# Expert tiles of a mixture-of-experts stage written out one behind the other, in place of a loop of turns of four

## What was changed

The loop over turns and its two written-out ends are replaced by 23 tiles in straight-line code on all five engines (the constant 24 becomes 23). Each of TensorE, ScalarE and VectorE loads all six packed words into registers once, ahead of its first tile; a word holds four expert numbers where it held six. VectorE packs with three operations in place of six. The order of work within and between tiles stays.

```diff
--- before.py
+++ after.py
@@ -16,7 +16,8 @@
 
 
 RING = 4
-MT = -(-(NT + NE - 1) // RING) * RING
+MT = NT + NE - 1
+WORDS = -(-MT // RING)
 NS = NE * NT
 BATCHES = ((0, 12), (12, 14), (14, 15), (15, 16))
 BATCH_OF_STEP = {NG: 0, NG + 2: 1, NG + 3: 2}
@@ -172,12 +173,12 @@
         chosen = sb("chosen", [P, NT, NE])
         best = sb("best", [P, 2, NT])
         tiles_of = sb("tiles_of", [P, 3, NE])
-        per_tile = sb("per_tile", [1, 1 + MT + 1])
+        per_tile = sb("per_tile", [1, WORDS * RING])
         skipped = sb("skipped", [1, MT, NE - 1])
         rows_skipped = sb("rows_skipped", [1, MT])
         row_of = sb("row_of", [1, MT], I32)
-        packed = sb("packed", [1, 2, MT // RING])
-        experts_of = sb("experts_of", [1, MT // RING], I32)
+        packed = sb("packed", [1, 2, WORDS])
+        experts_of = sb("experts_of", [1, WORDS], I32)
         slot_of = sb("slot_of", [P, NT], U32)
         empty_record = sb("empty_record", [P, REC])
         st_r = sb("st_r", [P, 6])
@@ -295,16 +296,10 @@
             if g is not None:
                 work(g, *args)
 
-        def experts_near(engine, i):
-
-            packed = engine.value_load(experts_of[0:1, bass.ds(i, 1)], min_val=0, max_val=NE ** (RING + 2) - 1)
-            return lambda r: (packed >> (3 * (r + 1))) & (NE - 1)
-
-        def tile_steps(engine, tiles):
-            tiles(0, True, False)
-            with engine.Fori(1, MT // RING - 1) as i:
-                tiles(i, False, False)
-            tiles(MT // RING - 1, False, True)
+        def experts(engine):
+
+            words = [engine.value_load(experts_of[0:1, i:i + 1], min_val=0, max_val=NE ** RING - 1) for i in range(WORDS)]
+            return lambda n: (words[n // RING] >> (3 * (n % RING))) & (NE - 1)
 
         @block.sync
         def _(sp):
@@ -349,7 +344,7 @@
             def load_slots(i, r):
                 row = sp.value_load(row_of[0:1, bass.ds(RING * i + r, 1)], min_val=0, max_val=(NS - 1) * P)
                 sp.dma_start(slot_z[:, r, :], slots[bass.ds(row, P), 0:D]).then_inc(z_loaded[r], 16)
-                if not isinstance(i, int):
+                if i > 0:
                     sp.wait_ge(rest_loaded[r], 16 * i)
                 sp.dma_start(slot_rest[:, RING * i + r, :], slots[bass.ds(row, P), D:REC]).then_inc(rest_loaded[r], 16)
 
@@ -357,15 +352,14 @@
                 sp.wait_ge(bank_filled[stage.bank("out")], stage.count("out", NG - 1) + 1)
             sp.wait_ge(rows_known, 1)
             sp.wait_ge(slots_written, 16 * NT)
-            for r in range(RING):
-                load_slots(0, r)
-            with sp.Fori(1, MT // RING) as i:
-                for r in range(RING):
+            for n in range(MT):
+                i, r = divmod(n, RING)
+                if i > 0:
                     bank = E.bank(("z", r))
                     sp.wait_ge(bank_filled[bank], E.count(("z", r), i - 1) + 1)
-                    load_slots(i, r)
+                load_slots(i, r)
             for r in range(RING):
-                sp.wait_ge(tokens_written[r], 16 * (MT // RING))
+                sp.wait_ge(tokens_written[r], 16 * len(range(r, MT, RING)))
 
         @block.tensor
         def _(pe):
@@ -683,28 +677,17 @@
                               start=(c == 0), stop=(c == 3))
                 last.then_inc(filled, 1)
 
-            def tiles(i, first, last):
-
-
-                expert = experts_near(pe, i)
-                if first:
-                    e_z(i, 0)
-                for r in range(RING):
-                    if r + 1 < RING:
-                        e_z(i, r + 1)
-                    elif not last:
-                        e_z(i + 1, 0)
-                    e_up(i, r)
-                    if r > 0:
-                        e_down(i, r - 1, expert(r - 1))
-                    elif not first:
-                        e_down(i - 1, RING - 1, expert(-1))
-                if last:
-                    e_down(i, RING - 1, expert(RING - 1))
-
             pe.wait_ge(experts_known, 1)
+            expert = experts(pe)
             pe.wait_ge(e_w2_loaded, 16)
-            tile_steps(pe, tiles)
+            e_z(0, 0)
+            for n in range(MT):
+                if n + 1 < MT:
+                    e_z(*divmod(n + 1, RING))
+                e_up(*divmod(n, RING))
+                if n > 0:
+                    e_down(*divmod(n - 1, RING), expert(n - 1))
+            e_down(*divmod(MT - 1, RING), expert(MT - 1))
 
         @block.scalar
         def _(act):
@@ -865,20 +848,14 @@
                     act.wait_ge(bank_filled[bank], E.count(("z", r), i) + 1)
                 nc.scalar.activation(w1_now[:, r % 2, :], e_w1[:, expert, :], ACT.Copy).then_inc(w1_now_ready, 1)
 
-            def tiles(i, first, last):
-                expert = experts_near(act, i)
-                if first:
-                    e_first(i, 0, expert(0))
-                for r in range(RING):
-                    if r + 1 < RING:
-                        e_first(i, r + 1, expert(r + 1))
-                    elif not last:
-                        e_first(i + 1, 0, expert(RING))
-                    e_relu(i, r, expert(r))
-
             act.wait_ge(experts_known, 1)
+            expert = experts(act)
             act.wait_ge(e_w1_loaded, 16)
-            tile_steps(act, tiles)
+            e_first(0, 0, expert(0))
+            for n in range(MT):
+                if n + 1 < MT:
+                    e_first(*divmod(n + 1, RING), expert(n + 1))
+                e_relu(*divmod(n, RING), expert(n))
 
         @block.vector
         def _(dve):
@@ -1227,14 +1204,15 @@
             now(V.tensor_reduce(rows_skipped[:], skipped[:], AX.X, ALU.add))
             now(V.tensor_tensor(rows_skipped[:], rows_skipped[:], first_row[0:1, :], ALU.add))
             V.tensor_scalar(row_of[:], rows_skipped[:], float((NS - 1) * P), None, ALU.min).then_inc(rows_known, 1)
-            now(V.tensor_reduce(per_tile[0:1, 1:1 + MT], ends, AX.X, ALU.add))
-            now(V.tensor_scalar(per_tile[0:1, 1:1 + MT], per_tile[0:1, 1:1 + MT], float(NE - 1), None, ALU.min))
-            column = [per_tile[0:1, m:m + MT - RING + 1:RING] for m in range(RING + 2)]
-            now(V.tensor_copy(packed[:, 0, :], column[RING + 1]))
-            for m in range(RING, 0, -1):
-                now(V.scalar_tensor_tensor(out=packed[:, (RING + 1 - m) % 2, :], in0=packed[:, (RING - m) % 2, :],
-                                           scalar=float(NE), in1=column[m], op0=ALU.mult, op1=ALU.add))
-            V.scalar_tensor_tensor(out=experts_of[:], in0=packed[:, RING % 2, :], scalar=float(NE), in1=column[0],
+            now(V.tensor_reduce(per_tile[0:1, 0:MT], ends, AX.X, ALU.add))
+            now(V.tensor_scalar(per_tile[0:1, 0:MT], per_tile[0:1, 0:MT], float(NE - 1), None, ALU.min))
+            column = [per_tile[0:1, m:m + (WORDS - 1) * RING + 1:RING] for m in range(RING)]
+            word = column[RING - 1]
+            for m in range(RING - 2, 0, -1):
+                now(V.scalar_tensor_tensor(out=packed[:, m % 2, :], in0=word, scalar=float(NE), in1=column[m],
+                                           op0=ALU.mult, op1=ALU.add))
+                word = packed[:, m % 2, :]
+            V.scalar_tensor_tensor(out=experts_of[:], in0=word, scalar=float(NE), in1=column[0],
                                    op0=ALU.mult, op1=ALU.add).then_inc(experts_known, 1)
 
             def e_inputs(i, r):
@@ -1264,25 +1242,16 @@
                 bank, drained = filled(E, ("y", r), i)
                 V.tensor_tensor(slot_out[:, r, :], bank[:, 0:D], x2_b2[:, r % 2, :], ALU.add).then_inc(drained, 1)
 
-            def tiles(i, first, last):
-                expert = experts_near(dve, i)
-                if first:
-                    e_inputs(i, 0)
-                for r in range(RING):
-                    if r + 1 < RING:
-                        e_inputs(i, r + 1)
-                    elif not last:
-                        e_inputs(i + 1, 0)
-                    e_relu(i, r, expert(r))
-                    if r > 0:
-                        e_finish(i, r - 1, expert(r - 1))
-                    elif not first:
-                        e_finish(i - 1, RING - 1, expert(-1))
-                if last:
-                    e_finish(i, RING - 1, expert(RING - 1))
-
             dve.wait_ge(experts_known, 1)
-            tile_steps(dve, tiles)
+            expert = experts(dve)
+            e_inputs(0, 0)
+            for n in range(MT):
+                if n + 1 < MT:
+                    e_inputs(*divmod(n + 1, RING))
+                e_relu(*divmod(n, RING), expert(n))
+                if n > 0:
+                    e_finish(*divmod(n - 1, RING), expert(n - 1))
+            e_finish(*divmod(MT - 1, RING), expert(MT - 1))
 
         @block.gpsimd
         def _(pool):
@@ -1397,17 +1366,14 @@
             steps(pool, step)
             scatter((NT - 1, NT))
 
-            def tiles(i, first, last):
-
-                for r in range(RING):
```

(16 more changed lines are left out.)

## The computation

```python
def _L0_ffn_ref(x, gate_w, gate_b, expert_bias, w1, b1, w2, b2):
    ...
    top_idx = jnp.argmax(gate_logits, axis=-1)
    out = jnp.zeros_like(x)
    for e in range(NUM_EXPERTS):                     # 8
        mask = (top_idx == e)[..., None].astype(x.dtype)
        h = jax.nn.relu(jnp.einsum('bsd,df->bsf', x, w1[e]) + b1[e])   # 128 -> 512
        y = jnp.einsum('bsf,fd->bsd', h, w2[e]) + b2[e]                # 512 -> 128
        out = out + mask * y
    return out
...
x = x + _L0_ffn_ref(_layernorm(x, axis=-1), ...)     # x: 32 x 64 x 128
```

## The kernel as it stood

| | |
|---|---|
| time, median of 3 runs | 609.28 us (606.28 to 610.47) |
| time of the profiled execution | 608.02 us |
| span of the profile | 606.2 us |
| busy over the span: PE, DVE, ACT, POOL | 89%, 67%, 58%, 21% |
| expert stage, 562 to 570 us: PE, DVE, ACT, POOL busy of 8 us | 7.58, 5.32, 4.36, 3.46 |
| the same, 586 to 594 us | 7.96, 5.67, 4.71, 3.93 |
| TensorE clock granted, 546 to 554 us, then 554 to 594 us | 0.57, 1.00 |

### Its profile

The page is one execution under the profiler, slowest core; times in us unless marked ns, Lnnn a source line. Parts: engine busy times, 40 slices in busy tenths (PEclk is TensorE's granted clock), DMA queues, the critical chain, the costliest instruction groups (busy, mean ns, idle before and its releaser), DMA issues.

```text
span 606.2 us, 18243 instructions
## 1 busy us (share of the span) xinstructions
PE 540.4 (89%) x6249; PEld 470.4 (78%) x6250; DVE 404.2 (67%) x1345; ACT 351.0 (58%) x644; POOL 124.8 (21%) x211
## 2 busy tenths in 40 slices
PE   1898999999999999999999999999999786419995
PEld 1776888888898979898989898989897675418995
DVE  1476676868677777777776868686857555354673
ACT  1455755666666666676767675757584544404552
POOL 4011111120202020202121202020201124411543
PEclk9999999999999999999999999999999969657999
DMA  8921120202020202011110202049000001103330
GB/s 253 296 82 38 43 81 1 81 2 78 0 78 0 78 1 77 20 58 42 36 64 14 75 3 78 0 91 298 1 2 2 1 28 46 52 23 84 93 90 11
DMA packets 37785, 36.38 MB, mean 60 GB/s; under 512 B 2578, under 2 KB 33865, under 8 KB 37752
## 3 DMA queue, kind: packets, MB, share of 16 engines
q1 hardware_dynamic: 36000, 32.62, 18.6%
q0 software_dynamic: 1664, 3.30, 1.8%
q10 hardware_dynamic: 88, 0.03, 0.0%
HBM read 15.94 MB, written 20.52 MB: 60 GB/s over the span
## 4 chain that ended last, share of the span: by engine, by line
PE 72%; DVE 11%; issue 7%; ACT 5%; DMA 2%; POOL 1%; ACTq 1%; DVEq 0%; SPq 0%; POOLq 0%
PE bank L473 10%; PE bank L530 9%; PE bank L518 9%; PE bank L500 6%; PE bank L509 4%; PE bank L459 4%; PE bank L675 4%; PE bank L682 3%; PE bank L461 3%; PE bank L460 3%; PE bank L567 3%; PE bank L551 3%; PE bank L453 2%; PE bank L585 2%; DVE clipped L1007 2%
## 5 line engine op out<-in xcount | busy, mean ns | idle before, releaser
L799 ACT ACTIVATE probs<-clipped 128x512 f32<-128x512 f32 x64 | 40.3, 630 | 62.1 <-DVE clipped L1007 62.0
L473 PE MATMUL bank<-lat_t,attn_weights 128*128 128x128 f32 x512 | 72.0, 284 | 0.4 <-DVE lat_t L985 0.4
L530 PE MATMUL bank<-h_t,attn_weights 128*128 128x128 f32 x512 | 70.1, 282 | 1.9 <-DVE h_t L985 1.9
L530 PEld LDWEIGHTS bank<-h_t,attn_weights 128*128 128x128 f32 x512 | 64.3, 198 | 2.7 <-issue 2.3
L473 PEld LDWEIGHTS bank<-lat_t,attn_weights 128*128 128x128 f32 x512 | 62.0, 191 | 3.5 <-DVE lat_t L985 0.6
L998 DVE SCALAR_TENSOR_TENSOR qk_t<-bank,phi_exp 128x512 f32<-128x512 f32 x64 | 44.2, 690 | 28.1 <-ACT phi_exp L809 27.8
L1007 DVE TENSOR_SCALAR clipped<-bank 128x512 f32<-128x512 f32 x64 | 44.0, 687 | 19.9 <-PE bank L461 19.7
L805 ACT ACTIVATE neg_relu<-bank 128x512 f32<-128x512 f32 x64 | 38.2, 598 | 29.3 <-PE bank L530 29.2
L991 DVE TENSOR_TENSOR t_lo<-bank,t_hi 128x512 fp32r<-128x512 f32 x64 | 43.9, 687 | 14.5 <-ACT t_hi L774 13.2
L774 ACT ACTIVATE t_hi<-bank 128x512 fp32r<-128x512 f32 x64 | 38.2, 597 | 24.7 <-PE bank L473 24.7
L1309 POOL TENSOR_TENSOR rstd_in<-var_in,minus_half 128x3 f32<-128x3 f32 x16 | 13.8, 863 | 181.7 <-DVE var_in L924 181.7
(11 more groups left out here) (197 smaller groups left out, 1249.6 us busy)
## 6 DMA issues: line engine op xcount, KB each, us to landing
slots_dram<-empty_record SPq DMA_DIRECT2D x16, 1028.0 KB, 5.9
ctx_in<-in_ctx_dram SPq DMA_DIRECT2D x16, 128.0 KB, 2.2
e_w<-in_L_ffn_w_dram SPq DMA_DIRECT2D x1, 2048.0 KB, 19.5
attn_weights<-slots_dram SPq DMA_DIRECT2D x24, 64.5 KB
o_l<-slots_dram SPq DMA_DIRECT2D x24, 64.0 KB
state<-in_x_dram SPq DMA_DIRECT2D x1, 896.0 KB, 9.6
e_w<-in_L_xattn_Wq_dram SPq DMA_DIRECT2D x1, 512.0 KB, 6.4
e_w<-in_L_xattn_Wkv_dram SPq DMA_DIRECT2D x1, 512.0 KB, 7.9
```

The lines of the kernel that those rows point to most:

```text
L473: last = mm(bank[:, m * P:(m + 1) * P], absorbed[:, 4 * k + m, :], lat_t[:], start=True, stop=True)
L530: last = mm(bank[:, m * P:(m + 1) * P], w[:, c * P:(c + 1) * P], h_t[:], start=True, stop=True)
L799: nc.scalar.activation(probs[:, b, c * 512:(c + 1) * 512], clipped[:, n % 2, :], ACT.Exp, scale=SCALE).then_inc(probs_ready, 1)
```

## Timing with the edit

New time over old: 0.9916, so faster.

The changed kernel takes 603.36 us, the median of 5 runs (601.84 to 603.69); the kernel before, run beside it, 607.18 us (606.28 to 610.47). The ratio is 0.9916, with a 95% interval of 0.9892 to 0.994: some 5.1 us less by the ratio, 3.8 us by the medians.

What follows compares the result with a forecast made beforehand. The prediction took TensorE's matmuls to bound the expert stage; from 609.3 us it took 3.3 us for turn starts and 1.9 us for one tile, added 0.3 us of delay, and got 604.4 us, range 601.5 to 607.5 us.

Steps and rivals of the forecast that it cites:

- TensorE bounds the stage, tile behind tile: In the expert stage the chain of waits runs almost only over TensorE's matmuls, tiles 1.90 us apart inside a turn.
- A tile is worth 1.90 us: In the expert stage, going from 24 tiles to 23 takes away one whole tile of 1.90 us.
- The turn starts cost 3.3 us and all of it goes: Across five turn starts 18 tiles take 37.50 us where 34.20 would do; the change removes all 3.3 us.
- It is the loop's jump and the read of the packed word that cost it: At turn starts, loop jump, load and address arithmetic of the turn's word together cost 3.3 us; no split given.
- Six reads up front cost 0.3 us on the path: Ahead of each engine's first tile, six register loads in place of one put 0.3 us of delay on the path.
- The slack that the prediction counted: Before the first matmul, ScalarE's weight copies had 1.9 us to spare, some 0.6 more since packing ends earlier.
- The tail keeps its length: At the kernel's end, the last scatters by GpSimd and the landing of the stores stay as they are.
- The way to the other side: code that is fetched once stalls TensorE by 0.3 us per tile: In the straight-line expert stage, fetching over 23 tiles would give 7 us back, for about 611 us.

## Looking back

### Why the prediction was right, and which terms were off

The main cause of the gain: TensorE no longer runs dry at the starts of the loop's turns, which gave back 3.16 us of the profiled 4.30 us (from tile 4 to tile 22 it took 37.50 us before and 34.34 us after), and one tile of 1.90 us is gone. Some 0.64 us was given away again ahead of the first product by the six register reads.

- *TensorE bounds the stage, tile behind tile.* Right. In the straight-line kernel it is busy for all of a stretch of 8 us, where it had been busy for 7.58 us, and its tiles stand 1.90 us apart.
- *A tile is worth 1.90 us.* Right. From tile 22 to the last product the stretch became 1.89 us shorter. With a tile taken from the loop and nothing else changed, the time was 604.75 us against 607.52 us (ratio 0.9936 to 0.9984); with a tile added to the straight-line kernel it was 605.05 us.
- *The turn starts cost 3.3 us and all of it goes.* The size was right: 3.16 us went, and of the rest 0.2 us are two steps of 2.0 us that straight-line code has. The five starts weren't alike: against 1.90 us per tile, the three behind a jump back cost 0.79 to 0.87 us each, the entry into the loop 0.57 us, and the start of the last turn, which was written out, 0.29 us.
- *It is the loop's jump and the read of the packed word that cost it.* The prediction named them together and left open how they share it. It takes both. With straight-line code and a word read per turn the starts cost 0.73 us in all, where jump and read together cost 3.4 us. With the loop kept and one word read ahead of it for all turns by TensorE and VectorE, the 18 tiles across five turn starts took 34.13 us, which is 1.90 us each and nothing over, and all 24 tiles took 604.21 us; but in that run TensorE had 31 register instructions for the experts' addresses where it had 103, so it doesn't price the read alone. That the loop's register enters the read's address plays no part: with the word read from a fixed place, and all 103 instructions there, it was 3.6 us.
- *Why it takes both.* Jump, register arithmetic and read are instructions of TensorE's sequencer. They run hidden while TensorE works off matmuls already handed to it, and show only by what exceeds that. The trace of the kernel before shows it at the loop's first jump back: 0.48 us of jump, then 0.66 us of read, and the next tile 0.58 us late, so that without the read nothing would show, and without the jump 0.10 us (estimates from these times; in straight-line code with a read that tile was at most 0.11 us late). The run with no loop and three reads in place of one agrees: its ten reads more cost 0.64 us each, and an idle piece of 1.1 to 1.2 us stood at each start. Inside the loop the late tile is followed by another step of 2.19 to 2.25 us, some 0.3 us over, in every loop in which TensorE reads; that one is seen in the traces and not explained by a run. A kernel with the loop, all the address arithmetic and no read was not run.
- *Who waits.* The read of VectorE was taken out together with TensorE's, never alone. But at the late tiles of the kernel before, nothing stands in front of TensorE that the profile shows, no VectorE instruction either, and three reads on TensorE alone were enough to bring the gaps back.
- *Six reads up front cost 0.3 us on the path.* This term was mis-sized: it was 0.64 us. From the first load of slots to the first product it was 3.78 us before and 4.42 us after, also 4.42 us in the straight-line kernel with 24 tiles, and 3.74 us with one read up front in straight-line code. The slack that the prediction counted was that of ScalarE (1.9 us, and some more because packing ends earlier). But TensorE must read its own six words before it can turn over the first tile: it started 3.50 us behind the first load of slots, where it had been 1.87 us. Of these 1.6 us only a part came onto the path, because before the change the first product had waited for the second tile's slots anyway (turned over 3.51 us behind the first load), and after it both tiles went through in a row. ScalarE, whose reads are 0.52 us each, began its copies 0.6 us sooner than TensorE its tile.
- *The tail keeps its length.* Nearly: from the last product to the end it was 7.60 us before and 7.18 us after. Of these 0.42 us, 0.34 us lie ahead of GpSimd's last scatter, which started 2.77 us behind the last product before and 2.43 us after. It isn't a matter of loop or straight-line code alone: the two other loops with 24 tiles have 2.76 and 2.77 us, but the loop with 23 tiles has 2.43 us, as the three other straight-line kernels do. What makes it, no run took apart. The rest is the time from the last scatter to the end, which was 4.75 to 5.12 us in the eight profiles.
- *The way to the other side: code that is fetched once stalls TensorE by 0.3 us per tile.* It didn't happen. Of 18 tiles, 16 stand 1.89 to 1.90 us apart and two 2.01 and 1.99 us. The Trainium skill ("Runtime: NRT & Kernel Launch", section "Instruction fetch mechanics") says that straight-line code is fetched ahead by the sequencer, mostly hidden. By that the trace agrees, with at most 0.1 us at two tiles. The same section warns that a taken branch whose target isn't in the current window stalls for a fetch; the loop with one word jumped back three times from tile 4 to tile 22 and lost nothing, so by that rule its target was in the window, or the fetch was hidden.
- The same section gives a register's load about 200 ns, for loads that by the same page come from HBM. The reads here are from on-chip memory and were slower: 0.52 us on ScalarE and 0.64 us on TensorE, of which the load instruction itself took about 0.3 us and a register instruction behind it 0.15 us. By 200 ns, five more reads would be 1.0 us (an estimate from that page), where ScalarE's took 2.60 us.

In total the forecast was 4.9 us less (609.3 to 604.4 us), and the ratio of 0.9916 says 5.1 us. The median of the changed kernel, 603.36 us, is 1.0 us under the forecast. The medians of the kernel before were 607.18 to 608.19 us when it was run more often, below the 609.28 us from which the sum set out, so the sum began one to two us too high. Its terms add up to 4.9 us, and the two profiles differ by 4.3 us. Some of that closeness is luck: the profile has 0.27 us more ahead of the first load of slots and 0.26 us more from the first product to tile 4, which the sum doesn't have, and they nearly cancel against the 0.42 us of the tail.

### What to carry to other kernels

In these kernels a register read from memory costs 0.5 to 0.7 us of the engine's sequencer, and a loop's jump back 0.5 us more; each can vanish behind queued matmuls and the two together not. So a gap at a loop's start is an argument against what stands there together: here leaving the reads, and with them most of the address arithmetic, out of the loop's turns got rid of the gaps without any unrolling (with the first turn's experts in every turn, so the words would still have to reach the engine some other way), and unrolling with the reads left in got rid of most of them. And reads that are moved ahead of a stage land on its first instruction; with five of the six reads spread over the stage the first product came 0.68 us sooner.

### What the runs showed of the hardware beyond that

TensorE's clock comes back at different points of the work. In all of these kernels the granted clock is 0.50 (1.2 GHz) when the expert stage begins, and it returns to 1.00 (2.4 GHz) during the first tiles. In the kernel before it fell just before 519 us, inside a stretch of 2.82 us in which TensorE ran nothing, and stayed low; the last 7.39 us ahead of the stage's first instruction TensorE ran nothing either. Counted from the first product the return took 5.3 us in the kernel before, 5.7 us after, 5.8 us with a word per turn in straight-line code, but 2.6 us with 24 straight-line tiles (by the granted clock in steps of 1 us). The kernel after and the one with 24 tiles differ by one constant. Their third tile was turned over 3.62 and 2.48 us ahead of the fourth, for the same work, and their fifth 7.49 and 6.20 us behind the first product. So 1.3 us of one execution hang on the clock; that the execution and not the constant decides it is likely, but with one profile each not shown. More comes from ahead of the stage: the last step of working out the tile rows began at 541.71 us in the profiled execution of the kernel before, at 539.71 us with a word per turn in straight-line code, and at 544.92 us in the loop with the fixed place, though nothing ahead of it was changed but the sizes of the tables. Two single profiles therefore don't tell a microsecond here; the stretches between marks in the stage do.
